# Attention heads on one core: five score buffers in a ring that runs on from head to head, and three masks of VectorE in every head

**Profile.** The page is one execution under the profiler, slowest core; times in us unless marked ns, Lnnn a source line. Parts: engine busy times, 40 slices in busy tenths (PEclk is TensorE's granted clock), DMA queues, the critical chain, the costliest instruction groups (busy, mean ns, idle before and its releaser), DMA issues.

```text
span 1675.2 us, 13547 instructions
## 1 busy us (share of the span) xinstructions
PE 1388.2 (83%) x4001; PEld 673.8 (40%) x4001; DVE 1430.3 (85%) x2116; ACT 1110.4 (66%) x1751; POOL 666.7 (40%) x489
## 2 busy tenths in 40 slices
PE   6999999976999960677799999889899006998998
PEld 3444444542444430354344444444464003444443
DVE  6654666579999999996999999998979999898973
ACT  3301215348999999974799999999737005778762
POOL 0000002204656666520356665554000007999950
PEclk9999999998999985798899999889989557999999
DMA  7702232010012100000201111210406111121201
GB/s 289 267 0 69 104 120 87 18 69 1 0 35 69 52 1 0 1 0 1 85 1 35 36 51 35 83 77 18 138 36 206 36 65 61 40 74 60 67 22 66
DMA packets 30032, 103.69 MB, mean 62 GB/s; under 512 B 4961, under 2 KB 5857, under 8 KB 29833
## 3 DMA queue, kind: packets, MB, share of 16 engines
q1 hardware_dynamic: 29960, 102.86, 17.6%
HBM read 96.99 MB, written 5.86 MB: 61 GB/s over the span
## 4 chain that ended last, share of the span: by engine, by line
PE 41%; DVE 24%; issue 15%; POOL 12%; ACT 8%; DMA 0%; SPq 0%; ACTq 0%; DVEq 0%; POOLq 0%
PE ps L1461 12%; POOL arena L485 11%; DVE arena L1341 8%; PE ps L1488 5%; PE ps L1708 4%; DVE arena L1144 4%; PE ps L1535 4%; PE ps L1557 3%; DVE ps L1144 3%; PE ps L1765 2%; PE ps L1505 2%; DVE ps L1257 2%; PE ps L1806 2%; ACT arena L602 1%; ACT arena L594 1%
## 5 line engine op out<-in xcount | busy, mean ns | idle before, releaser
L1461 PE MATMUL ps<-arena 128*128 128x512 f32 x858 | 377.7, 596 | 13.0 <-ACT arena L672 11.7
L1144 DVE SCALAR_TENSOR_TENSOR arena<-arena 128x1354 bf16<-128x1354 f32 x182 | 294.8, 1622 | 0.6
L471 POOL TENSOR_SCALAR arena<-arena 128x1 f32<-128x1 f32 x192 | 180.7, 941 | 262.5 <-ACT arena L594 261.0
L594 ACT ACTIVATE arena<-arena 128x1354 bf16<-128x1354 f32 x192 | 273.5, 1424 | 9.7 <-POOL arena L465 3.7
L602 ACT ACTIVATE arena<-arena 128x1354 bf16<-128x1354 f32 x192 | 270.8, 1410 | 0.0
L485 POOL TENSOR_TENSOR arena<-arena 128x1354 f32<-128x1354 f32 x68 | 219.7, 3269 | 94.0 <-DVE arena L1424 94.0
L1144 DVE SCALAR_TENSOR_TENSOR ps<-arena 128x1354 f32<-128x1354 f32 x154 | 251.2, 1631 | 0.8 <-DVE arena L1159 0.3
L1461 PEld LDWEIGHTS ps<-arena 128*128 128x128 f32 x858 | 163.3, 191 | 215.4 <-issue 199.0
L472 POOL TENSOR_SCALAR arena<-arena 128x1 f32<-128x1 f32 x192 | 238.3, 1241 | 18.6
L1806 PE MATMUL ps<-arena 128*128 128x512 f32 x528 | 209.1, 555 | 18.4 <-ACT arena L886 11.4
L1557 PE MATMUL ps<-arena 128*128 128x512 f32 (+2 forms) x568 | 188.3, 483 | 17.4 <-ACT arena L680 12.8
(11 more groups left out here) (198 smaller groups left out, 1819.1 us busy)
## 6 DMA issues: line engine op xcount, KB each, us to landing
arena<-adjT_blocks SPq DMA_DIRECT2D x44, 704.0 KB, 4.1
arena<-score_rows SPq DMA_DIRECT2D x23, 677.0 KB, 4.2
arena<-adj_rows SPq DMA_DIRECT2D x22, 704.0 KB, 4.2
arena<-adjT_rows SPq DMA_DIRECT2D x22, 704.0 KB, 5.5
arena<-L_gnn_U SPq DMA_DIRECT2D x4, 1024.0 KB, 9.1
x_spill<-arena SPq DMA_DIRECT2D x1, 2816.0 KB, 9.1
arena<-x_spill SPq DMA_DIRECT2D x1, 2816.0 KB, 10.8
arena<-x SPq DMA_DIRECT2D x1, 2048.0 KB, 10.9
```

Of the source, the lines that this page charges most:

```text
L471: step(e.tensor_scalar(ge[:, c], signs[:, c], float(N), mid[:, c], ALU.add, ALU.mult))
L594: e.activation(ACT_SCRATCH[0], E[:, t, :], ACT.Sign, bias=mid[:, t:t + 1], accum_out=signs[:, t:t + 1]).then_inc(S["act_sum"], 1)
L1144: e.scalar_tensor_tensor(out=scratch, in0=E[:, t, :], scalar=mid[:, t:t + 1], in1=E[:, t, :], op0=ALU.is_gt, op1=ALU.mult, accum_out=Fm[:, ...
L1461: last = e.matmul(acc, lhs[:, k, :], rhs[:, k, :], start=(k == 0), stop=(k == NT - 1 and not last_open))
```

**Timings so far.**

| what | value |
|---|---|
| median of three runs | 1675.99 us |
| the profiled execution's own time | 1677.55 us |
| its span in the trace | 1675.2 us |
| VectorE busy, whole span | 1430.3 us (85%) |
| TensorE busy, whole span | 1388.2 us (83%) |
| ScalarE busy, whole span | 1110.4 us (66%) |
| GpSimd busy, whole span | 666.7 us (40%) |

**Task.**

```python
Wh = jnp.einsum('nf,hfd->hnd', x, W)
e_src = jnp.einsum('hnd,hd->hn', Wh, a1)
e_dst = jnp.einsum('hnd,hd->hn', Wh, a2)
e = jax.nn.leaky_relu(e_src[:, :, None] + e_dst[:, None, :], ALPHA)
e = jnp.where(adj[None] > 0, e, NEG)
att = jax.nn.softmax(e, axis=-1)
h = jnp.einsum('hnm,hmd->hnd', att, Wh)
h = jax.nn.elu(h)
...                       # four small dense layers, added to x
```

**Change tried.** The score buffers become five, the fifth lying behind the two exponential buffers in the same region. Both rings, of five and of four, are indexed by the number of the tile counted over all heads, and the waits for a free buffer count likewise. Every head now gives tiles 2, 5 and 9 to VectorE's mask.

```diff
-    TP = [view(o + b * NP, N) for o in (oST, oE) for b in range(2)]
+    TP = [view(o + b * NP, N) for o in (oST, oE) for b in range(2)] + [view(oE + 4 * NP, N)]
     PP = [view(o + b * NP, N) for o in (oPT, oE + 2 * NP) for b in range(2)]
-    BY_VECTOR = ((2, 5, 9), (3, 9)) * (HEADS // 2)
+    BY_VECTOR = ((2, 5, 9),) * HEADS
...
-    def ring_free(e, sem, h, k):
-
-        if h * NT + k >= 4:
-            e.wait_ge(sem, h * NT + k + 1 - (3 if k < 3 else 4))
+    def ring_free(e, sem, h, k, ring):
+
+        if h * NT + k >= len(ring):
+            e.wait_ge(sem, h * NT + k + 1 - len(ring))
+
+    def in_ring(ring, h, k):
+        return ring[(h * NT + k) % len(ring)]
...
-                    e.tensor_tensor(out=TP[k % 4], in0=TP[k % 4], in1=maskT[:, k, 0:N], op=ALU.add).then_inc(S["t_masked"], 1)
+                    T = in_ring(TP, h, k)
+                    e.tensor_tensor(out=T, in0=T, in1=maskT[:, k, 0:N], op=ALU.add).then_inc(S["t_masked"], 1)
...
-                    ring_free(e, S["p_used"], h, k)
-                    e.activation(PP[k % 4], TP[k % 4], ACT.Exp, bias=ed2[:, k, h:h + 1]).then_inc(S["p_exp"], 1)
+                    ring_free(e, S["p_used"], h, k, PP)
+                    e.activation(in_ring(PP, h, k), in_ring(TP, h, k), ACT.Exp, bias=ed2[:, k, h:h + 1]).then_inc(S["p_exp"], 1)
...
-                    ring_free(e, S["p_exp"], h, k)
-                    e.scalar_tensor_tensor(out=TP[k % 4], in0=HIGH_ROW[b], scalar=ed8[:, k, h:h + 1], in1=low,
+                    ring_free(e, S["p_exp"], h, k, TP)
+                    e.scalar_tensor_tensor(out=in_ring(TP, h, k), in0=HIGH_ROW[b], scalar=ed8[:, k, h:h + 1], in1=low,
                                            op0=ALU.add, op1=ALU.max).then_inc(S["t_own" if k in BY_VECTOR[h] else "t_ready"], 1)
                     if k - 1 in BY_VECTOR[h]:
                         e.wait_ge(S["t_own"], given(h, k - 1, BY_VECTOR))
-                        T = TP[(k - 1) % 4]
+                        T = in_ring(TP, h, k - 1)
                         e.tensor_tensor(out=T, in0=T, in1=maskT[:, k - 1, 0:N], op=ALU.add).then_inc(S["t_masked_own"], 1)
...
-                        last = e.matmul(head_bank(h, c)[:, 0:z - a], WS[b][:, k, :], PP[k % 4][:, a:z], start=(k == 0), stop=(k == NT - 1))
+                        last = e.matmul(head_bank(h, c)[:, 0:z - a], WS[b][:, k, :], in_ring(PP, h, k)[:, a:z], start=(k == 0), stop=(k == NT - 1))
```

**After the run.** The edit hardly moved the run time (-0.45%).

The changed kernel takes 1669.31 us, the median of six runs (1667.09 to 1670.59), beside 1676.72 us of six runs of the kernel before; the ratio is 0.9955, with a 95% interval of 0.9945 to 0.9965. The profiled executions have spans of 1667.7 and 1675.2 us, 7.5 us apart.

What follows compares the result with a forecast made beforehand. GpSimd was taken to pace the head stage: its masks fall from 219.7 to 214.6 us and, with some 4 us of gaps closed, up to 9 us go, of which 5 us were counted. Forecast 1671 us, between 1665 and 1677.5.

Steps and rivals of the forecast that it cites:

- GpSimd paces the head stage: From about 1391 us on, the chain runs through GpSimd's masks back to back, in blocks of 48.81 us.
- TensorE's part: At the last head only, the chain goes to TensorE for 25.24 us, which the change leaves alone.
- Some 4 us of gaps close: GpSimd's gap of about 1.5 us behind ScalarE's copying out comes three times; a fifth buffer should close it.
- Four masks moved take 5.1 us from GpSimd, 219.7 to 214.6: Four of GpSimd's 68 head-stage masks go to VectorE, saving GpSimd 11.1 us and costing it 6.0.
- The price put on each operation of VectorE that runs beside GpSimd's masks: In the head stage, each VectorE mask or division with two SBUF operands costs GpSimd some 1.5 us.
- The 34 us of excess: GpSimd's 68 masks at 0.50 us above their 2.77 us median, put down to VectorE's 20 masks and three divisions.
- VectorE at 211.3 us will not allow all of the 9 us; a little over half, 5: VectorE's head-stage scores, masks and divisions rise from 201.0 to 211.3 us, so 5 us of up to 9 are gained.
- The discount: The 4 us held back from the possible 9 because VectorE and GpSimd, close in load, would stall each other.
- the forecast's sum: GpSimd's saving from four moved masks plus its closed gaps in the head stage, up to 9 us.
- the 2.59 us counted for a mask: Time charged to VectorE in the head stage for each of the four added masks.
- The way to a loss: VectorE becomes the pace, its added masks stretch to 3.5 us and GpSimd's equally; the time ends at 1678 us.

**Why the time fell, and where the prediction was right and where not.**

The main cause: the fifth score buffer takes away the wait of GpSimd, the engine that paces the heads, behind ScalarE's copying out of a head, and only with that wait gone do the four masks moved to VectorE shorten the time by more than about 1 us. With the new buffers (five for the scores, both rings running on) but the old shares of the masks the kernel took 1672.84 us beside 1676.62 before; with three masks of VectorE in every head on the old buffers, 1675.31; with both, 1669.31 beside 1676.72. Without its fifth buffer the changed kernel took 1675.27 us and GpSimd's gaps were 8.0 us, where the changed kernel has 1.6.

- *GpSimd paces the head stage.* Right. In both kernels the chain runs through its masks from about 1392 us to the second mask of the last head, and 6.9 of the 7.5 us between the two spans lie there. It leaves them for the gaps and, in the changed kernel, for two stretches of 14 us through ScalarE and VectorE beside which GpSimd works on. From that mask to the end of the last head's matmuls it was 27.8 us and is 27.5, so the change left TensorE's part nearly alone, as forecast.
- *Some 4 us of gaps close.* Right in size: 3.8 us before. With the new buffers and the old shares of the masks they close wholly (GpSimd waits 90.2 us, all before the first head); with the masks moved as well 1.6 us remain, behind VectorE's divisions.
- *Four masks moved take 5.1 us from GpSimd, 219.7 to 214.6.* Right: 214.2. The price put on each operation of VectorE that runs beside GpSimd's masks, 1.5 us, was a little high: it was 1.32 where a pair of masks is compared in the trace and 1.30 with VectorE's masks cut to one column. The 34 us of excess had been shared among 20 masks and three divisions; the three finishing steps stretch GpSimd's masks too, and 34 / 26 is 1.3.
- *VectorE at 211.3 us will not allow all of the 9 us; a little over half, 5.* This is the term that was mis-sized: 7.4 us came by the medians. The discount was 4 us, for the two engines stalling each other. What the trace shows of such stalls on the way to the last head is two gaps of 0.53 us behind VectorE's divisions, 1.1 us; another 1.4 us did not count because the fourth mask comes when the chain has gone over to TensorE, which the forecast's sum did not take off. On the other side 0.6 us came outside that way. The load itself came out as forecast (137.4 + 63.6 + 11.3 = 212.3 us of scores, masks and divisions), in part by luck, since the 2.59 us counted for a mask holds waiting (the shortest took 1.56). And VectorE did become busy without a break, 195.41 of the 195.41 us up to the last head, where it was 185.86 of 202.27. The stretch up to the last head, of the kernel before (length, then busy time and count of TensorE, its weight loads, VectorE, ScalarE and GpSimd, then granted clock, DMA share and GB/s):

```profile
1390.75:1593.02 202.27, 185.92 (x477) 89.91 (x477) 185.86 (x108) 148.95 (x134) 196.69 (x63) 0.97 0.20 65
```

and of the kernel after:

```profile
1390.56:1585.97 195.41, 183.12 (x474) 88.85 (x475) 195.41 (x111) 148.52 (x134) 192.56 (x59) 0.97 0.21 68
```

A VectorE busy throughout looks like the limit, but some 26 us of its mask time is waiting for GpSimd inside the instruction (24 masks at 2.65 us where the shortest takes 1.55). With a fourth mask per head, eight more in all, the kernel took 1669.21 us and the masks' total stayed at 63.5 us. So VectorE had room that its busy time did not show, and the discount for it was too large.
- *The way to a loss: VectorE's masks stretch to 3.5 us and GpSimd's equally.* This did not come. VectorE's masks went from 2.59 to 2.65 us in the mean, and each held GpSimd up for no more than about 1.4 us (its longest mask took 4.11 us, its median one 2.77).

Not settled is whether the fifth buffer needs the running on over the heads: no kernel had the fifth buffer without it. Nor is it settled what would still be gained by another split of the masks. With VectorE's masks cut to one column the stage was TensorE's, at 1661.05 us, but that leaves their work out.

**What to carry to other kernels.**

When a pacing engine shows short waits that recur once per round, see which buffer the releasing instruction was waiting for; one more buffer can be worth more than moved work, and moved work may give next to nothing until it is there (with the masks moved, 1675.3 us without the buffer and 1669.3 with it). Between VectorE and GpSimd, work with two SBUF operands is not handed over at full price: here each mask moved took 2.7 us off GpSimd and 1.3 came back as blocking. A busy time that holds waiting for another engine is no bound: compare the mean of an instruction with its shortest before taking an engine for full.

**What the runs showed of the hardware.**

VectorE's wait for GpSimd appears in the records as busy time, not as idle time. With VectorE's masks cut to one column of 1354, such an addition took 145 to 2121 ns, 966 at the median:

```profile
L1433 DVE TENSOR_TENSOR arena<-arena x24: 145/966/2121, 1396.4 to 1593.6; 128x1 f32<-128x1 f32 x24
```

Its work is at most the shortest of these; all above 145 ns is waiting. What it waits for is seen at its end:

```profile
1394.70 2.75 POOL L489 TENSOR_TENSOR arena<-arena 128x1354 f32<-128x1354 f32 x1
1396.36 1.11 DVE L1433 TENSOR_TENSOR arena<-arena 128x1 f32<-128x1 f32 x1
```

GpSimd's mask ended at 1397.45, VectorE's one column at 1397.47. And what a mask of VectorE's meets depends on who begins: in the kernel with four masks per head, VectorE's mask begun 0.16 us ahead of GpSimd's took 1.56 us and GpSimd's 4.03:

```profile
1541.45 1.56 DVE L1433 TENSOR_TENSOR arena<-arena 128x1354 f32<-128x1354 f32 x1
1541.61 4.03 POOL L489 TENSOR_TENSOR arena<-arena 128x1354 f32<-128x1354 f32 x1 [0.52 <-DVE arena L1428]
```

Either way GpSimd loses about 1.3 us; it is only VectorE's own time that the order changes.
